# Products of the shifted outputs moved from VectorE to GpSimd in a gated-delta-rule decoder kernel

## The edit

`shift_outputs` leaves VectorE's program and enters GpSimd's, between its query products and its decays. Two semaphores are new: VectorE raises `w_done` with the last operation of a block's second half, and GpSimd raises `shifted` with the third product, for which `weigh_outputs` waits. GpSimd also waits for `prod_ready` of the block before ahead of the first product.

```diff
-                step(dve.tensor_tensor(rest, rest, tmp[:, 0:k * NB], ALU.add))
-                done()
+                ins = dve.tensor_tensor(rest, rest, tmp[:, 0:k * NB], ALU.add)
+                if x and u == 2:
+                    ins.then_inc(q["w_done"], 1)
+                    wait("w_done", n + 1)
+                else:
+                    step(ins)
+                    done()
...
         def weigh_outputs(n):
 
             wait("out_done", n)
             wait("queries_done", n + 1)
+            wait("shifted", n + 1)
...
             if n:
-                shift_outputs(n - 1)
                 weigh_outputs(n - 1)
...
                 if mid == CH:
                     step(ins)
-                    shift_outputs(n)
                     weigh_outputs(n)
...
         if ch:
-            shift_outputs(N8 - 1)
             weigh_outputs(N8 - 1)
...
+        def shift_outputs(n):
+
+            t = 8 * n
+            wait("w_done", n + 1)
+            wait("prod_ready", n)
+            a4, w4 = (m[:, t:t + 8, :].rearrange("p (x t) b -> p x (t b)", x=2) for m in (A, W))
+            z1, z2, z3 = (Z[:, a:a + 2 * f].rearrange("p (x f) -> p x f", x=2) for a, f in ((0, 96), (192, 64), (320, 32)))
+            step(pool.tensor_tensor(z1, a4[:, :, NB:], w4[:, :, 0:3 * NB], ALU.mult))
+            done()
+            step(pool.tensor_tensor(z2, a4[:, :, 2 * NB:], z1[:, :, 0:2 * NB], ALU.mult))
+            done()
+            pool.tensor_tensor(z3, a4[:, :, 3 * NB:], z2[:, :, 0:NB], ALU.mult).then_inc(q["shifted"], 1)
...
                 query_products(n + 1)
+            shift_outputs(n)
             if n + 2 < N8:
                 decays(n + 2)
```

More of the change, by code:

```diff
@@ L195 @@
     gram_done=len(GRAMS), gram_vec=N8, gram_key=N8, gram_act=len(MERGES), gram_pool=pool_masks(len(MERGES) - 1),
-    v4_ready=N8, prod_ready=N8, out_done=N8, o_ready=N8, turn_done=len(STEPS), turned=len(STEPS),
+    v4_ready=N8, w_done=N8, shifted=N8, prod_ready=N8, out_done=N8, o_ready=N8, turn_done=len(STEPS), turned=len(STEPS),
     merge_done=len(STEPS), merged=len(STEPS), first_done=firsts(len(STEPS)), first_merged=firsts(len(STEPS)),
@@ L200 @@
 BY_CHUNK = dict(
-    v_ready=(N8, N8 - 1), pold_ready=(N8 - 1, N8), rescaled=(len(rescaled_mids(0)), len(rescaled_mids(1))),
+    v_ready=(N8, N8 - 1), pold_ready=(N8 - 1, N8),  rescaled=(len(rescaled_mids(0)), len(rescaled_mids(1))),
     kt_done=(QUADS, 0), vt_done=(QUADS, 0), kt_out=(QUADS, 0), vt_out=(QUADS, 0), st_done=(QUADS, 0),
@@ L914, in to_end @@
             return dve.tensor_tensor(dst, W[:, t:t + 4, :], CE[:, n % 2, x, 0:4, :], ALU.mult)
[L916 to L926, removed]
         def weigh_outputs(n):
```

## The computation

```python
def step(St, inp):
    kt, qt, vt, at, bt = inp
    Sk = jnp.einsum('bhij,bhj->bhi', St, kt)
    err = Sk - vt
    Sn = at[..., None] * St - (bt[..., None] * err)[..., None] * kt[:, :, None, :]
    ot = jnp.einsum('bhij,bhj->bhi', Sn, qt)
    return (Sn, ot)
```

## The kernel as it stood

| what | value |
|---|---|
| time, median of 3 runs | 2046.53 us (2046.25 to 2051.34) |
| the profiled execution | 2051.3 us, its span 2049.5 us |
| TensorE busy | 1508.6 us, 74% |
| VectorE busy | 1411.1 us, 69% |
| ScalarE busy | 762.7 us, 37% |
| GpSimd busy | 736.0 us, 36% |
| chain that ended last | VectorE 40%, TensorE 39%, issue 11%, ScalarE 7%, GpSimd 1% |

### Its profile

The page is one execution under the profiler, slowest core; times in us unless marked ns, Lnnn a source line. Parts: engine busy times, 40 slices in busy tenths (PEclk is TensorE's granted clock), DMA queues, the critical chain, the costliest instruction groups (busy, mean ns, idle before and its releaser), DMA issues.

```text
span 2049.5 us, 19295 instructions
## 1 busy us (share of the span) xinstructions
PE 1508.6 (74%) x4898; PEld 907.1 (44%) x4902; DVE 1411.1 (69%) x2980; ACT 762.7 (37%) x1829; POOL 736.0 (36%) x1213
## 2 busy tenths in 40 slices
PE   6757877787778777787688777877787777627744
PEld 2235555653345555452455556533455554402222
DVE  5877677528577677458676775285776774589977
ACT  4623322246413323256233233464223223456533
POOL 0355355103155355103553551031553551016513
PEclk9879989899888989899798898998889898859977
DMA  3100000012000000021000000110000000200000
GB/s 124 39 13 1 1 1 0 1 41 62 20 1 1 1 1 0 1 72 40 12 1 1 0 1 1 41 62 21 0 1 0 1 1 0 77 0 0 0 0 21
DMA packets 11579, 34.06 MB, mean 17 GB/s; under 512 B 1864, under 2 KB 5328, under 8 KB 10448
## 3 DMA queue, kind: packets, MB, share of 16 engines
q1 hardware_dynamic: 11472, 32.84, 4.8%
HBM read 31.78 MB, written 1.05 MB: 16 GB/s over the span
## 4 chain that ended last, share of the span: by engine, by line
DVE 40%; PE 39%; issue 11%; ACT 7%; DMA 1%; POOL 1%; DVEq 0%; SPq 0%; POOLq 0%; ACTq 0%
PE psum L490 9%; DVE V L827 8%; PE psum L431 7%; DVE PD L904 4%; DVE W L908 3%; DVE m_h L1520 3%; PE psum L612 3%; PE psum L409 3%; PE psum L384 2%; PE psum L593 2%; DVE V L1008 2%; PE psum L456 2%; DVE psum L1515 2%; DVE RP L955 2%; DVE W L897 2%
## 5 line engine op out<-in xcount | busy, mean ns | idle before, releaser
L431 PE MATMUL psum<-KQ,K 128*128 128x256 f32 x640 | 295.2, 580 | 5.5 <-ACT scr L702 2.2
L827 DVE SCALAR_TENSOR_TENSOR V<-V,vec 128x512 f32<-128x512 f32 x288 | 241.4, 847 | 70.0 <-ACT V L675 62.9
L384 PE MATMUL psum<-xT,wall 128*128 128x512 f32 x512 | 248.0, 631 | 27.6 <-ACT A L662 17.2
L490 PE MATMUL psum<-scr,VT 128*128 128x128 f32 (+3 forms) x768 | 209.8, 388 | 78.5 <-issue 37.9
L955 DVE TENSOR_TENSOR RP<-RP,psum 128x128 f32<-128x128 f32 (+3 forms) x312 | 114.7, 404 | 140.5 <-PE psum L490 138.5
L431 PEld LDWEIGHTS psum<-KQ,K 128*128 128x128 f32 x640 | 164.2, 284 | 85.5 <-ACT scr L702 32.0
L490 PEld LDWEIGHTS psum<-scr,VT 128*128 128x128 f32 x768 | 131.8, 224 | 139.0 <-issue 91.9
L456 PE MATMUL psum<-cst,V 128*128 128x128 f32 x320 | 90.3, 314 | 112.7 <-DVE V L1008 58.8
L384 PEld LDWEIGHTS psum<-xT,wall 128*128 128x128 f32 x512 | 101.1, 202 | 159.4 <-issue 101.9
L713 ACT COPY VT<-psum 128x128 f32<-128x128 f32 x320 | 78.8, 270 | 242.2 <-PE psum L456 241.7
L1135 POOL TENSOR_TENSOR scr<-K,KQ 128x192 f32<-128x192 f32 (+2 forms) x192 | 118.8, 645 | 74.3 <-PE psum L409 38.2
(11 more groups left out here) (223 smaller groups left out, 3140.3 us busy)
## 6 DMA issues: line engine op xcount, KB each, us to landing
wall<-in_wall SPq DMA_DIRECT2D x32, 512.0 KB, 3.6
wall<-in_wg SPq DMA_DIRECT2D x4, 1024.0 KB, 4.8
wall<-in_wo SPq DMA_DIRECT2D x4, 1024.0 KB, 4.7
x<-in_x SPq DMA_DIRECT2D x1, 1024.0 KB, 6.0
V<-in_xT SPq DMA_DIRECT2D x1, 1024.0 KB, 7.8
f_w<-in_w1T SPq DMA_DIRECT2D x1, 1024.0 KB, 5.3
f_w<-in_w2T SPq DMA_DIRECT2D x1, 1024.0 KB, 7.4
f_w<-in_w3T SPq DMA_DIRECT2D x1, 1024.0 KB, 9.9
```

The source lines that it names most:

```text
L384: mm = pe.matmul(PJ[j % 4][:, :], wall[:, hl % HALF, mat, kt, :], xc[:, kt, :], start=(kt == 0), stop=(kt == KT - 1))
L431: pe.matmul(out, kk, qq, start=True, stop=True).then_inc(q["gram_done"], 1)
L490: pe.matmul(out, VT[:, s % RV, :], rhs, start=True, stop=True, skip_group_check=True)\
L827: ins = dve.scalar_tensor_tensor(out=cv[i % 2], in0=raw[i % 2][:, B * k:B * k + CW], scalar=vec[:, g, hl, TAPS * mat + k:TAPS * mat + k + ...
```

## On the chip

The edit cost 0.92% of the run time.

The changed kernel takes 2068.62 us (median of 6 runs, 2064.12 to 2077.8) against 2047.03 us before (6 runs, 2046.25 to 2051.75): ratio 1.0092, 95% interval 1.0077 to 1.0107. It is 0.9% slower; the forecast was 2030 us and a range up to 2050 us.

The account below looks back on a forecast made before the run. Inside a chunk VectorE was taken to set the pace in some blocks, TensorE in others. Some 60 us gross shrank to 0.5 us net in each of 32 blocks, 16 us, giving 2030 us, between 2008 and 2050 us.

Parts of the forecast that it names:

- The products are on the path in about half of the blocks, some 60 us gross: Between a block's halves: VectorE's three products lie on the path in 32 of 64 blocks, 1.9 us each, some 60 us.
- the block that I had read: The block at 1609 us, where the three products lie on the chain of waits for 1.93 us.
- The correction comes about 1.8 us later and that block still gains about 0.2 us: Block at 1609 us: GpSimd's correction of W, moved 1.8 us later, ends near 1613.5; the block gains about 0.2 us.
- Some of the rest lost to VectorE operations that are longer while GpSimd runs: VectorE operations lengthen beside GpSimd, taking an unsized part of the relief; 0.5 us net remains in each of 32 blocks.
- The other side that I named: Late correction makes VectorE wait, GpSimd work stretches its steps: 0.4 us net cost in 32 blocks, about 2059 us; slower 0.16.

## Review

### Why the prediction was wrong

**The main cause.** The move took 45.1 us out of the stretch between the two halves of a block, summed over the 64 blocks, and 61.0 us came back elsewhere. What turned the gain into a loss is that GpSimd's three products read SBUF while VectorE works through short operations that each depend on the last, and those get longer. With the products replaced by memsets that take as long in GpSimd's queue (1379 against 1382 ns a block) but read nothing, the kernel took 2022.98 us, 0.9873 of the kernel before, where the change itself took 1.0092 of it. That 2.2% is what the reads cost. By stages, the memsets bring the first halves down by 22.4 us and the time between blocks (turns, merges forward, scalings) by 23.8 us, give 10.2 us of it back between the halves, and leave the two other prices of the move where they were: about 24 us more of waiting for the correction (GpSimd's late part of the second half's values) and 17 us longer second halves.

VectorE's 128x128 additions with both inputs in SBUF show the collision one by one: beside a product they took 425 to 574 ns (26 cases), beside a memset 291 to 293 ns (26 cases), and beside nothing of GpSimd's 291 to 294 ns. The Trainium skill says on its page "SBUF — State Buffer", section "Who interferes with whom", that a VectorE instruction with two SBUF inputs contends with a GpSimd instruction that reads SBUF, not with one that only writes it. The traces here agree on both counts. VectorE's multiplication of the merge's product (what TensorE carries from a block's first half into its second), which has one operand in PSUM and in 43 of the 64 blocks before and 44 after ran beside a GpSimd instruction that reads SBUF, did not change (419 ns on average before, 422 ns after).

**"The products are on the path in about half of the blocks, some 60 us gross": the price of one block was too high.** The stretch between the two halves, where the products had stood, fell by 45.1 us (300.4 to 255.3). From the first product to the end of the third the kernel before took 92.5 us in its 64 blocks, so about half of it came off the path, but at a mean of 1.44 us a block and not the 1.9 us of the block that I had read. There the products ran beside GpSimd's mask and correction and were themselves stretched; one block later they took 0.35, 0.29 and 0.22 us:

```profile
1626.75 0.35 DVE L921 TENSOR_TENSOR Z<-A,W 128x192 f32<-128x192 f32 x1
1627.14 0.29 DVE L923 TENSOR_TENSOR Z<-A,Z 128x128 f32<-128x128 f32 x1
...
1627.46 0.22 DVE L925 TENSOR_TENSOR Z<-A,Z 128x64 f32<-128x64 f32 x1
```

With the products left out on both engines the whole kernel gained 32.6 us (2017.94 against 2050.49 us): arriving earlier, VectorE already waits 11.0 us more for the correction, and its second halves run beside GpSimd's key and query products for 69 us instead of 32 and last 18.8 us longer. The relief that can be had at all was half of what I summed.

**"The correction comes about 1.8 us later and that block still gains about 0.2 us": mis-sized.** In the block that I had read (its second half starts at 1613 us before and at 1620 us after), the end of GpSimd's correction moved from 12.73 to 15.28 us after the second half's start of the block before, 2.55 us later and not 1.8, because GpSimd's masks also took longer (3.13 against 2.56 us) and its query products began 0.76 us later. VectorE reached the merge's product 1.57 us sooner and then waited 2.27 us, so the addition came 0.66 us later and not 0.2 us sooner. Over the execution VectorE's waits for the correction ahead of that addition are 26.4 us, against 1.9 us before.

**"Some of the rest lost to VectorE operations that are longer while GpSimd runs": the step that failed.** I put the remainder at a gain of 0.5 us in each of 32 blocks with no number for this term. By the runs it is 2.2%, some 45 us, between the change (2068.62 us) and the memsets (2022.98 us), as much as the whole relief. Between the memsets and no products at all there are 5 us (2022.98 and 2017.94 us, intervals that overlap). That is the net cost of the later queue: 13.5 us more of waits, but first halves that are 15.7 us shorter, beside which GpSimd's later masks now run for 40 us instead of 58. The other side that I named, the late correction together with stretched steps at about 2059 us, is the one that came; the measured 2068.62 us is beyond it, 0.67 us in each of 32 blocks where I gave that case 0.4 us.

**My first theory after the result, that the late correction is the main cause, did not hold.** Moving the correction ahead of the masks in GpSimd's queue removed its waits (55.1 to 29.9 us from the second half's first operation to the addition) and brought the changed kernel back to 1.0011 of the kernel before, 2054.94 us, just above the 2052 us that this theory allowed. The same exchange in the kernel before, which hardly waits, cost it 0.8% by making the second halves 17.0 us longer, so the waits alone may be worth more than the exchange showed. But the memsets kept every wait, and that kernel was still 2.2% faster than the change: the waits are a second price, not the main one.

**What depends on the rest of GpSimd's queue.** With GpSimd's masks of the merges left out in both kernels, moving the products gains 1.2% (ratios of 0.9716 and 0.9838 to the kernel before, 1991.81 and 2019.28 us): the first halves still grow by 14.4 us beside the products, but the waits grow by 7.9 us only and the second halves, long already, by 1.9 us. So the reads alone do not make the move a loss; it loses as part of a queue that is full at that point.

**What stays open.** TensorE's granted clock was 0.869 before, 0.846 with the change and 0.866 with the memsets. In the block after the one above, the clock was at the lower of its two levels (granted 0.50, 1.2 GHz) from the turn of V on in the changed kernel, while before it was granted 0.87 in the first 1.7 us from that turn and 0.50 in the next 2.1 us; from the turn to the next second half took 14.82 against 14.36 us. TensorE had idled 4.7 us ahead of that turn, and 2.2 us before. Of the 23.8 us that lie between blocks between the change and the memsets, 11.4 us pass up to the end of VectorE's last scaling of V, which is longer beside the products; the other 12.2 us pass behind it, while TensorE turns and merges. How much of these 12.2 us is the clock was not separated: in that stretch it was granted 0.81 with the change and 0.84 with the memsets, but before, at 0.90, the stretch took no less time than with the memsets (312.9 and 311.6 us). Nor was it tried whether products started elsewhere in GpSimd's queue would meet fewer of VectorE's steps.

### What to carry to other kernels

Work moved from VectorE to GpSimd is not off VectorE's path while both read SBUF. Before moving it, find which of VectorE's two-input operations will run beside it, and price their stretch from rows where such pairs already overlap (here a 128x128 addition took 0.29 us alone and up to 0.57 us beside a product). An engine that reaches a meeting point earlier gains only up to the next partner's arrival, so shift every later wait by the relief and see which one then ends last. A block read as an example can itself be stretched by such an overlap, so take the mean of all blocks. To tell queue time from contention, put an instruction of equal length that reads nothing in the place of the suspect.

### What the runs showed that was not expected

Order alone on GpSimd, with the same instructions, is worth 0.8% of the whole kernel (with the masks behind the correction the kernel before took 1.0081 of its time), in a kernel where GpSimd is on 1% of the chain. And the collisions run both ways: beside VectorE's rescale of 2048 columns (2.30 us) GpSimd's 128-column addition to W was recorded with 2.38 us instead of 0.46, and three such cases bring that group's mean to 1077 ns in the last round of the changed kernel.
